# One key and one semaphore per 128-column chunk for the transposing DMAs of an adaLN block

### What is the reference?

```python
sa, ca, ga, sb, cb, gb = split(silu(c) @ wmod)            # per sequence, 1024 each
ga, gb = sign(ga)*max(|ga|, .25), sign(gb)*max(|gb|, .25)
h = layernorm(x) * (1 + ca) + sa                          # x: 16 x 2048 x 1024, float32
q, k, v = h @ Wq, h @ Wk, h @ Wv                          # 16 heads of 64
energy = einsum('nahd,nbhd->nab', q, k)                   # 16 x 16 per sequence
o = einsum('nab,nbsd->nasd', softmax(energy / 8), v).reshape(N, S, 1024)
x = x + ga * (o @ Wo + bo)
h = layernorm(x) * (1 + cb) + sb
w = top-2 gate weights of softmax(max(h @ gate_W, 1e-4))  # 8 experts
x = x + gb * sum_e w_e * (h @ expert_W[e] + expert_b[e]) / 2
```

### What was edited?

Every transposing DMA gets a semaphore for its chunk k, and writes a key for its chunk; matmuls and copies read the key of the chunk that they use. Before, the eight `WVP` (and `VPT`, and `h2T` of one buffer) transposes all wrote one key and counted on one semaphore; `H1T` already had a key per chunk, and a semaphore per group and chunk, which becomes one per chunk for all groups. The `h2T` semaphore is no longer per buffer but per chunk. The two staging loads of the modulation write the per-chunk keys too.

```diff
@@ emit_mod
-                    writes=[skey])
+                    writes=[skey] + [f"{skey}:{k}" for k in range(NCHUNK)])
...
-                            reads=["csil", skey], writes=wkey)
+                            reads=["csil", f"{skey}:{k}"], writes=wkey)
@@ a_rd
-            ctx.dma("S", f"h1r{gg}_{k}",
+            ctx.dma("S", f"h1r{k}",
@@ mid
-            eng, dnm, wk = (("S", "wvr", "WVPg")
-                            if (k % 2 == 0 or "wvr" not in SPLIT_TR)
-                            else ("Y", "wvrY", "WVPgY"))
-            ctx.dma(eng, dnm, lambda e, k=k: e.dma_start(
+            ctx.dma("S", f"wvr{k}", lambda e, k=k: e.dma_start(
                 WVP[:, k, :], wvscr[:, 128 * k:128 * k + 128], transpose=True),
                 reads=[f"wvscr:{g}" for g in range(NCHUNK)],
-                writes=[wk])
+                writes=[f"WVPg:{k}"])
@@ b1_tile
-                    reads=[f"h1Tg:{gg}:{k}", "WVPg", "WVPgY"],
+                    reads=[f"h1Tg:{gg}:{k}", f"WVPg:{k}"],
@@ b1_vtr
-            ctx.dma(eng, dnm, lambda e, c=c: e.dma_start(
+            ctx.dma("S", f"vtr{c}", lambda e, c=c: e.dma_start(
                 VPT[:, c, :], vscr[:, 128 * c:128 * c + 128], transpose=True),
                 reads=[f"vscr:{t}" for t in range(NT)],
-                writes=[wk])
+                writes=[f"VPTg:{c}"])
@@ b2_tile
-                    reads=["VPTg", "VPTgY"], writes=["scrT0"])
+                    reads=[f"VPTg:{a // 2}"], writes=["scrT0"])
@@ ffn_rd
-            eng, dnm, wk = (("S", f"h2r{gbuf}", f"h2Tg:{gbuf}")
-                            if (k % 2 == 0 or "h2r" not in SPLIT_TR)
-                            else ("Y", f"h2rY{gbuf}", f"h2TgY:{gbuf}"))
-            ctx.dma(eng, dnm, lambda e, k=k, gg=gg, gbuf=gbuf: e.dma_start(
-                h2T[gbuf][:, k, :],
-                h2scr[GS * gg:GS * gg + GS, 128 * k:128 * k + 128],
-                transpose=True),
-                reads=[f"h2s:{uu}" for uu in range(GT * gg, GT * (gg + 1))],
-                writes=[wk])
+            ctx.dma("S", f"h2r{k}", lambda e, k=k, gg=gg, gbuf=gbuf:
+                    e.dma_start(
+                        h2T[gbuf][:, k, :],
+                        h2scr[GS * gg:GS * gg + GS, 128 * k:128 * k + 128],
+                        transpose=True),
+                    reads=[f"h2s:{uu}" for uu in range(GT * gg, GT * (gg + 1))],
+                    writes=[f"h2Tg:{gbuf}:{k}"])
@@ ffn_mm (gate and expert matmuls)
-                    reads=[f"h2Tg:{gbuf}", f"h2TgY:{gbuf}", "gatew"],
+                    reads=[f"h2Tg:{gbuf}:{k}", "gatew"],
...
-                            reads=[f"h2Tg:{gbuf}", f"h2TgY:{gbuf}"] + keys,
+                            reads=[f"h2Tg:{gbuf}:{k}"] + keys,
@@ the two loads of WVTS
-        writes=[f"WVTS:{g}" for g in range(NCHUNK)] + ["wvts_stage"])
+        writes=[f"WVTS:{g}" for g in range(NCHUNK)] + ["wvts_stage"]
+        + [f"wvts_stage:{k}" for k in range(NCHUNK)])
```

More of the change, by code:

```diff
@@ L577, in b1_vtr @@
         for c in range(NCHUNK):
-            eng, dnm, wk = (("S", "vtr", "VPTg")
-                            if (c % 2 == 0 or "vtr" not in SPLIT_TR)
-                            else ("Y", "vtrY", "VPTgY"))
-            ctx.dma(eng, dnm, lambda e, c=c: e.dma_start(
+            ctx.dma("S", f"vtr{c}", lambda e, c=c: e.dma_start(
                 VPT[:, c, :], vscr[:, 128 * c:128 * c + 128], transpose=True),
                 reads=[f"vscr:{t}" for t in range(NT)],
-                writes=[wk])
+                writes=[f"VPTg:{c}"])
     def b2_tile(n, rt, psO, ok, xbuf, xk, xsem):
```

### What did one profiled run look like?

How to read it: one execution, slowest core, us unless ns; L and a number is a source line. 1 busy time by engine, 2 the same in 40 slices (tenths; PEclk the granted TensorE clock), 3 DMA queues, 4 the chain that set the end, 5 groups by cost and what they waited for, 6 DMA issues and landing times.

```text
span 2847.4 us, 21171 instructions; the slowest of 8 cores (2831.5 to 2847.4 us)
## 1 busy us (share of the span) xinstructions
PE 1743.4 (61%) x7394; PEld 671.3 (24%) x7394; DVE 1077.8 (38%) x1490; ACT 79.1 (3%) x106; POOL 96.0 (3%) x154
## 2 busy tenths in 40 slices
PE   1056634622255455335254103999899999999998
PEld 0022211200022122112011001333333333333333
DVE  0355421112445544202244221454445555444443
ACT  0000000000000000000000000000000000000000
POOL 1000010010000000100000100000000000000000
PEclk8577867755577777668566556999999999999999
DMA  4933113375233231032443695121212221211010
GB/s 61 162 78 78 45 23 62 78 110 107 98 101 97 86 105 60 19 59 55 107 126 125 140 189 99 38 52 38 60 38 52 48 64 41 49 42 18 16 23 15
DMA packets 188903, 204.00 MB, mean 72 GB/s; under 512 B 129888, under 2 KB 129904, under 8 KB 188800
## 3 DMA queue, kind: packets, MB, share of 16 engines
q0 software_dynamic: 31344, 64.18, 14.7%
q1 hardware_dynamic: 37648, 109.08, 12.2%
q10 hardware_dynamic: 119808, 29.38, 5.7%
HBM read 136.54 MB, written 79.74 MB: 76 GB/s over the span
## 4 chain that ended last, share of the span: by engine, by line
PE 50%; DMA 25%; DVE 15%; issue 5%; ACTq 2%; ACT 1%; SPq 0%; POOL 0%; DVEq 0%; POOLq 0%
PE psA L816 12%; PE psB L816 12%; PE psC L816 8%; DMA h2Tt<-h2scr 3%; DMA xb<-x 3%; DMA vscr<-vtm 3%; DMA hb<-wmod 3%; PE psC L603 2%; PE psA L468 2%; DMA WVP<-wvscr 2%; ACTq L445 2%; PE psB L826 2%; PE psA L826 2%; PE psA L603 2%; DMA H1T<-h1scr 2%
## 5 line engine op out<-in xcount | busy, mean ns | idle before, releaser
L816 PE MATMUL psA<-expw,h2Tt 128*128 128x512 bf16 x1536 | 353.4, 384 | 21.0 <-DVE accb L835 20.9
L816 PE MATMUL psB<-expw,h2Tt 128*128 128x512 bf16 x1536 | 348.2, 380 | 0.0
L816 PE MATMUL psC<-expw,h2Tt 128*128 128x512 bf16 x1024 | 232.1, 380 | 0.0
L459 PE MATMUL psB<-WK,H1T 128*128 128x512 bf16 x512 | 142.8, 425 | 134.6 <-DVE sqdump L411 84.4
L816 PEld LDWEIGHTS psA<-expw,h2Tt 128*128 128x128 bf16 x1536 | 144.1, 98 | 212.5 <-issue 56.1
L840 DVE SCALAR_TENSOR_TENSOR accb<-psB,gsc,accb 128x1024 f32<-128x1024 f32 x96 | 123.2, 1284 | 184.9 <-PE psB L826 89.9
L816 PEld LDWEIGHTS psB<-expw,h2Tt 128*128 128x128 bf16 x1536 | 142.4, 98 | 199.4 <-issue 40.8
L481 PE MATMUL psE<-ksb,qsb 128*128 128x128 bf16 x256 | 25.5, 259 | 196.2 <-DVE qsb L476 179.0
L840 DVE SCALAR_TENSOR_TENSOR accb<-psA,gsc,accb 128x1024 f32<-128x1024 f32 x64 | 82.2, 1284 | 157.8 <-PE psA L826 157.8
L603 PE MATMUL psC<-WO,scrT 128*128 128x512 bf16 x256 | 80.8, 486 | 89.3 <-DVE scrT L595 89.3
L562 PE MATMUL psA<-WVP,H1T 128*128 128x512 bf16 x256 | 69.5, 434 | 106.8 <-DMA WVP<-wvscr 87.2
(11 more groups left out here) (151 smaller groups left out, 1398.6 us busy)
## 6 DMA issues: line engine op xcount, KB each, us to landing
xb<-x SPq DMA_DIRECT2D x48, 512.0 KB, 6.3
x1scr<-x1b SPq DMA_DIRECT2D x32, 512.0 KB, 2.8
out<-x1b SPq DMA_DIRECT2D x32, 512.0 KB, 4.9
x1r<-x1scr SPq DMA_DIRECT2D x32, 512.0 KB, 5.1
expw<-expw POOLq DMA_DIRECT2D x8, 2048.0 KB, 79.2
out<-accb POOLq DMA_DIRECT2D x32, 512.0 KB, 6.1
h1scr<-hb SPq DMA_DIRECT2D x32, 256.0 KB, 2.1
hb<-wmod POOLq DMA_DIRECT2D x32, 256.0 KB, 4.7
```

What stands on the lines that cost most here:

```text
L459: top(lambda e, k=k, h=h, t=t: e.matmul(psB[:, 512 * h:512 * h + 512], H1T[:, k, 128 * t:128 * t + 128], WK[:, k, 512 * h:512 * h + 512], ...
L816: toff=toff: e.matmul(ps[:, 512 * h:512 * h + 512], h2T[gbuf][:, k, toff:toff + 128], view[:, k, 512 * h:512 * h + 512], start=(k == 0), s ...
```

### What were the times without the change?

| what | value |
|---|---|
| time, median of 2 runs | 2853.41 us (2849.68 to 2857.13) |
| profiled execution, its time / span of its slowest core | 2848.94 / 2847.4 us |
| TensorE busy | 1743.4 us, 61% of the span |
| VectorE / ScalarE / GpSimd busy | 38% / 3% / 3% |
| chain of work that ended last, shares | TensorE 50%, DMA 25%, VectorE 15%, issue 5% |
| sequence 0: first `WVP` transpose of the chain, first v matmul | at 432.47, at 462.14 us |
| DMA share of 1225 to 1256 us (`WVP`, sequence 1) | 0.44 |
| DMA share of 1350 to 1388 us (`VPT`, sequence 1) | 0.59 |
| DMA share of 1600 to 1770 us (expert weights, first h2 groups) | 0.89 |
| TensorE busy of 1770 to 2847 us (experts) | 1053.61 of 1077 us, granted clock 0.99 |

### Faster or slower?

New time over old: 0.973, so faster.

The changed kernel takes 2775.11 us (median), the kernel before 2853.26 us: ratio 0.973, 95% interval 0.9695 to 0.9765, by which it takes 77 us less. Some executions fall into a slower state of the chip; the times given for a kernel are medians over all its executions, the ratios are of the fast ones alone. The profiled execution has a span of 2768.3 us on its slowest core, 79.1 us less than before. Busy times stay (TensorE 1752.4 us, VectorE 1077.7); what went is idle time. In the rows of after, L547, L575 and L741 are the transposes of `WVP`, `VPT` and `h2T`, L559 is a v matmul, L597 an output matmul, L734 a store of h2, L760 a gate matmul, L770 the gate's exponential and L810 an expert matmul.

A forecast was written before the change was run, and what follows sets the result against it. The prediction took TensorE to idle, where the change acts, until eight serial transposes had landed. Its terms 17 + 17 + 31 + 12 = 77 us took 2853 to about 2778 us, with a range of 2755 to 2812.

The forecast's parts named there:

- `WVP`, 17 us in each sequence: First v tile: last chunk lands after some 14 us, matmuls follow chunk by chunk; 17 us less in each sequence.
- `VPT` of sequence 1, 31 us: First output matmul of sequence 1, held 37 us: first two tiles need only chunk 0, about 5 to 6 us remain.
- `H1T` and `VPT` of sequence 0, nothing: VPT of sequence 0 lies behind the modulation loads and gives nothing; H1T gives nothing either.
- The experts' start, 12 us: First expert tile: waits raised to group 1, first matmul hardly moves from 1745, but a later stall goes; 12 us less.
- The stall ahead of the fourth expert: Experts' stage: ScalarE's queue is free for the gate's exponential, so the stall of 10.4 us before 1769.96 goes.
- The way to the other side: Experts' start: transposes no faster together beside the weights, first tile some 75 us later, eating other gains; about 2865 us.

### Why was the prediction right, and what it left out?

The forecast was 2778 us in a range of 2755 to 2812; 2775.11 was measured, 77 us less than before by the ratio, where the terms 17 + 17 (`WVP`, two sequences) + 31 (`VPT`) + 12 (the experts' start) add up to 77. Each term lies near what was measured, but the agreement of the sum to the microsecond is luck: by the medians over the eight cores the four places gave 18.3, 18.2, 30.2 and 8.5 us, so that errors of both signs cancel.

The main cause: eight transposes that waited for each other, and a reader that waited for all of them, stood on the path at four places, and the change takes 77.9 us out of these four (275.1 us before, 197.2 after on the slowest cores; 76.7 by the medians over the cores). It is two mechanisms. With the issue free but every reader waiting for all eight the kernel took 2806.5 us; with the transposes chained and readers waiting by chunk it took 2817.81 us; neither alone makes the gain.

- **`WVP`, 17 us in each sequence.** Right: 18.0 and 18.5 us (from the first transpose to the second v tile, 34.7 to 16.7 and 33.3 to 14.8). It is mainly the overlap: chaining the transposes again took 13.8 and 14.4 us of it back. Reading by chunk adds the rest (with every reader waiting for all eight, 4.1 and 4.3 us were lost by the medians over the cores). The estimate that the last chunk lands after some 14 us, from issues 1.3 us apart and the DMA share of 0.44, held: in sequence 1 the eighth chunk's matmuls began 14.0 us after the first issue (1224.37 less 1210.39).
- **`VPT` of sequence 1, 31 us.** Right: 29.7 us. Its reader needs one chunk at a time, so the readers' keys do it: changed alone in the kernel before, with the transposes still serial, they made 2826.46 us, 30 us less, and this wait went from 36.7 to 5.6 us. Overlap alone would give 13.2 us (36.7 to 23.5).
- **`H1T` and `VPT` of sequence 0, nothing.** Right as far as the traces tell. By the medians over the cores the first `WVP` transpose, which comes after the `H1T` stage of sequence 0, starts at 426.2 us (428.3 before), and from the first `VPT` transpose of sequence 0 to the first output matmul it takes 116.1 us (117.1 before).
- **The experts' start, 12 us.** Right in its mechanism: 11.8 us on the slowest core, 8.5 by the medians over the cores. The prediction held that the first matmul hardly moves, because with one semaphore per chunk its waits are raised to group 1, whose last store comes late. So it was: the first expert matmul came 144.5 us after the stage's first broadcasts (143.7 before, medians), and the chain of waits runs over group 1's last store and its transposes. What it left out is a second limit close behind the first: the raise alone costs little. With a semaphore per buffer and chunk, which takes the raise away, the first expert matmul came at 138.6 us (median), 6 us earlier, and the time was 0.9714 of before against 0.973, which can't be told apart. There group 0's own transposes ended the wait: beside the loads of the expert weights they landed 8 to 11 us apart, against 13 to 15 us one by one. The Trainium skill (DMA: Bandwidth & Descriptors, Queues, rings and completion order) says that an SDMA engine goes round its queues packet by packet. All transposes are in ScalarE's queue, so by that rule more of them in flight would not by itself buy a larger part of a full engine. The trace fits that in part: the stretch is full, with a DMA share of 1.11, and yet the transposes came faster than one by one. No run here isolates it.
- **The stall ahead of the fourth expert.** Right: the gate's exponential no longer stands behind a second serial group in ScalarE's queue, and the 10.4 us are gone.
- **The way to the other side.** It said that beside the weights the transposes go no faster together than singly, and that the raised wait then costs 75 us. The first half came out in part (8 to 11 us apart instead of 13 to 15). The second did not: even with the transposes chained again, and the raise kept, the first expert matmul came only 20 us later than before (164.1 against 143.7 us, medians over the cores; 12 us on the slowest), since group 1's transposes took some 2.7 us each by then, where the first of group 0 had taken 14.

### What carries over to other kernels?

When several DMAs fill one buffer, ask two things apart: must each wait for the one before, and must the reader wait for all? A shared key imposes both. A reader that walks the chunks slowly (`VPT`, two tiles of 13 us for each chunk) needs only its own key; one that needs all chunks at once (`WVP`) needs the DMAs in flight together, with a semaphore each. Before counting on the overlap, look at the DMA share of that stretch: at 0.44 the chain was mostly waiting, and 28 us from the first issue to the last chunk became 14; at 0.9 and more the engines were already full, and 83 us for the eight transposes of a group became 78. And a semaphore that two groups share makes the reader of the first wait for the second: here some 6 us of the experts' start.

### What did the hardware show that was not expected?

In a full stretch (DMA share 1.08 from 1590 to 1680 us in after) the transposes also hold up the queue that issues them. The view of the tile h2T in after (issue time in ns, min/median/max; first and last start):

```profile
L741 ACTq DMA_TRANSPOSE h2Tt<-h2scr x64: 1122/1150/15195, 1597.7 to 2474.9; - x64
```

The median issue takes 1.15 us, the longest 15.2 us, and the sixteen of the first two groups kept ScalarE's queue until 1678. The longest h2T issue in the kernel before, where each waited for the one before, was 1.87 us, though a `VPT` issue, four times as large, reached 6.2 us there too. So with transposes in flight together beside heavy loads, the queue's later work (here the gate's exponential) can be held by the issue itself: with the semaphore per buffer and chunk it began 6.3 us after the VectorE operation ahead of it (L768 at 1674.15, the table load at 1680.42).
